# Four state-space layers and cross-attention on one core: moving GpSimd's and ScalarE's side work and the z projections to other steps of a software pipeline

### What is the reference?

```python
def mamba_block(x, ip_w, cw, cb, xp_w, dtp_w, dtp_b, A_log, Dp, op_w):
    xz = jnp.einsum('bsd,ed->bse', x, ip_w)
    xi, z = jnp.split(xz, 2, axis=-1)
    conv = depthwise_causal_conv(xi, cw) + cb          # 4 taps
    xi = silu(conv)
    dt, Bm, Cm = jnp.split(jnp.einsum('bse,fe->bsf', xi, xp_w), [DR_, DR_ + DS_], axis=-1)
    dt = jax.nn.softplus(jnp.einsum('bsr,er->bse', dt, dtp_w) + dtp_b)
    dA = jnp.exp(dt[..., None] * -jnp.exp(A_log))
    dBu = dt[..., None] * Bm[:, :, None, :] * xi[..., None]
    # h = dA * h + dBu along s;  y = sum over the states of h * C
    y = (ys + xi * Dp) * jax.nn.silu(z)
    return jnp.einsum('bse,de->bsd', y, op_w)
for l in range(4):
    h = h + mamba_block(rmsnorm(h, norm_w[l]), ...)
```

### What does the change do?

Pieces of side work stand at other steps of the same queues; no instruction is added or removed. On GpSimd the norm product goes from step 1 to 2, the residual from 19 to 21, the softplus product of the second group from 2 to 3, and for the next unit's first group the softplus product from 24 to 25 and the scaled input from 28 to 29 (the softplus sum stays at 26). The eight z chunks of TensorE and ScalarE stood at steps 19 and 24 to 30 and now stand at 24 to 31. ScalarE scales the skip tails and the skip diagonals after step 27 instead of 26.

```diff
-            **{23 + c: (("z", c),) for c in range(1, 2 * ET)}, 19: (("z", 0),)}
+            **{24 + c: (("z", c),) for c in range(2 * ET)}}
...
-                if s == 19 and not early(i, 1):
+                if s == 21 and not early(i, 1):
                     residual(i - 1)
-                if s == 1 and ahead:
+                if s == 2 and ahead:
                     norm(i + 1)
-                elif s == 2:
+                elif s == 3:
                     tail_times_w(i, 1)
                 elif s == 4:
                     plus_relu(i, p, 1)
                 elif s == 7:
                     scaled_input(i, p, 1)
                 if ahead:
-                    if s == 24:
+                    if s == 25:
                         tail_times_w(i + 1, 0)
                     elif s == 26:
                         plus_relu(i + 1, q, 0)
-                    elif s == 28:
+                    elif s == 29:
                         scaled_input(i + 1, q, 0)
...
-            elif s == 26:
+            elif s == 27:
                 skip_tails(k, p)
                 skip_diagonals(k)
```

### What did one profiled run look like?

One profiled execution on the slowest core, in us unless ns is written; L12 is line 12 of the kernel. 1 busy time (PEld: TensorE's weight loads), 2 busy tenths in 40 slices (PEclk: granted clock), 3 DMA queues, 4 the chain that ended last, 5 costly groups with the idle time before them and its releaser, 6 DMA issues. The chain is left out here.

```text
span 2397.1 us, 22947 instructions
## 1 busy us (share of the span) xinstructions
PE 2156.4 (90%) x6128; PEld 1103.1 (46%) x6128; DVE 2158.1 (90%) x2330; ACT 1614.8 (67%) x2651; POOL 1896.6 (79%) x1201
## 2 busy tenths in 40 slices
PE   7698989898999899998989898989899997778988
PEld 5344445454535454444445453535354543333333
DVE  2899999999999999999999999999999999975552
ACT  5777686859586868677686859586868685433432
POOL 0789898989999898989898989899998989940000
PEclk9899999899989999999999899999999998988999
DMA  4344433544354443443434344442543444410000
GB/s 124 142 144 154 158 136 136 184 142 159 113 193 158 138 156 136 171 154 138 168 138 159 139 144 173 148 154 105 198 158 140 158 140 158 147 35 0 9 9 18
DMA packets 89026, 319.75 MB, mean 133 GB/s; under 512 B 14720, under 2 KB 19264, under 8 KB 88896
## 3 DMA queue, kind: packets, MB, share of 16 engines
q1 hardware_dynamic: 86256, 318.23, 37.6%
q10 hardware_dynamic: 2640, 0.06, 0.1%
HBM read 314.97 MB, written 3.28 MB: 133 GB/s over the span
## 5 line engine op out<-in xcount | busy, mean ns | idle before, releaser
L416 POOL TENSOR_TENSOR arena<-arena 128x1152 f32<-128x1152 f32 x512 | 1349.4, 2635 | 186.4 <-DVE arena L848 186.3
L848 DVE TENSOR_TENSOR_SCAN arena<-arena,ps 128x576 f32<-128x576 f32 x1024 | 1332.5, 1339 | 8.6 <-PE ps L507 4.0
L507 PE MATMUL ps<-arena,ident 128*128 128x512 f32 x2048 | 1074.7, 639 | 115.8 <-POOL arena L416 112.9
L840 DVE TENSOR_TENSOR ps<-ps,arena 128x576 f32<-128x576 f32 x1024 | 720.6, 751 | 1.8 <-ACT ps L707 1.6
L507 PEld LDWEIGHTS ps<-arena,ident 128*128 128x128 f32 x2048 | 383.6, 199 | 506.5 <-issue 260.5
L699 ACT ACTIVATE arena<-dt,nega 128x575 f32<-128x575 f32 x512 | 379.6, 766 | 0.3
L699 ACT ACTIVATE arena<-arena,nega 128x575 f32<-128x575 f32 x512 | 377.5, 766 | 0.4
L497 PE MATMUL ps<-xn,w_in 128*128 128x288 f32 x1024 | 313.0, 433 | 16.2 <-ACT sz L603 9.3
L497 PEld LDWEIGHTS ps<-xn,w_in 128*128 128x128 f32 x1024 | 201.8, 201 | 188.6 <-issue 53.8
L465 PE MATMUL ps<-wexp,conv_diag 128*128 128x288 f32 x992 | 259.7, 405 | 0.0
L382 POOL TENSOR_TENSOR arena<-arena 128x128 f32<-128x128 f32 x512 | 236.8, 462 | 0.1
(11 more groups left out here) (161 smaller groups left out, 1893.0 us busy)
## 6 DMA issues: line engine op xcount, KB each, us to landing
arena<-bc_rows SPq DMA_DIRECT2D x512, 576.0 KB, 4.5
w_in<-in_w_dram SPq DMA_DIRECT2D x4, 1024.0 KB, 5.1
w_out<-out_w_dram SPq DMA_DIRECT2D x4, 512.0 KB, 3.9
arena<-w_dram SPq DMA_DIRECT2D x2, 1024.0 KB, 6.4
outT_dram<-arena SPq DMA_DIRECT2D x8, 256.0 KB, 2.0
h<-xT_dram SPq DMA_DIRECT2D x2, 768.0 KB, 9.0
bc_rows<-rstd SPq DMA_DIRECT2D x16, 72.0 KB, 1.6
h<-xT_dram SPq DMA_DIRECT2D x2, 256.0 KB, 5.6
```

The costliest lines, as they stand in the source:

```text
L416: nc.gpsimd.tensor_tensor(t[:], t[:], row, ALU.mult).then_inc(c_mul, 1)
L507: mm = nc.tensor.matmul(y_ps[:, lo:lo + MAIN], ident[:], st[s % SLOTS][:, e, 0:MAIN], start=n == 0, stop=n == NS - 1)
L840: nc.vector.tensor_tensor(dbu[:, at], u_ps[:, at], Bs[:, s % ROWS, :], ALU.mult).then_inc(dbu_ok, 1)
L848: nc.vector.tensor_tensor_scan(st[s % SLOTS][:, e, :], dA[s % SLOTS][:, e, :], dbu[:, T * e:T * e + T], 0.0, ALU.mult, ALU.add).then_inc(s ...
```

### How long did it take before?

| | before |
|---|---|
| median of 3 runs | 2397.97 us |
| lowest and highest | 2392.58 and 2399.03 us |
| profiled execution, its own time | 2398.93 us |
| its span in the profile | 2397.1 us |
| TensorE's granted clock, mean | 0.947 |
| busy: PE, DVE, ACT, POOL | 2156.4, 2158.1, 1614.8, 1896.6 us |
| scans on DVE (1024) | 1332.5 us, 1339 ns each |
| input products on DVE (1024) | 720.6 us, 751 ns each |
| products with C on POOL (512) | 1349.4 us, 2635 ns each |
| tail additions on POOL (512) | 236.8 us, 462 ns each |

### Faster or slower?

The edit hardly moved the run time (+0.36%).

| | before | after |
|---|---|---|
| median | 2397.96 us (10 runs) | 2406.36 us (10 runs) |
| lowest and highest | 2392.58, 2400.73 us | 2403.01, 2408.82 us |
| ratio to before, 95% interval | | 1.0036 [1.0027, 1.0044] |
| span of the profiled execution | 2397.1 us | 2406.6 us |
| mean granted TensorE clock | 0.947 | 0.953 |

A forecast was written before the change was run, and what follows sets the result against it. VectorE was taken to bound the kernel through sixteen units; 1.0 us of copy wait against 0.7 us won at the gate gave +0.3 to +0.6 us per 15 boundaries, some +6 us: 2404 us, range 2395 to 2412.

The forecast's parts named there:

- the gates inside a unit: VectorE's wait for the gate inside each unit, about 2 us (1.98), comes from TensorE's unmoved chunks and was expected to stay.
- the softplus product behind step 25's product with C: GpSimd's queue, no longer held by the softplus product's wait for ScalarE, starts and ends some 0.5 us earlier.
- the copy waits 1.0 us: At unit boundaries the scaled input would end at 1220.2, VectorE's copy was due at 1219.21, so it waits 1.0 us.
- the gates at unit ends give back 0.7 us each: At 15 unit ends, about 10 us of gate waits, estimated 0.7 us each; each shrinks by 0.4 to 1 us.
- norm, residual and z chunks fall into slack: The moved norm, residual and z chunks fall into slack and cost nothing.
- The rival: Later norm and residual smooth GpSimd's backlog, copy hardly waits, end gates' 10 us won: 2388 us; faster by over 0.3%: 0.12.

### Why was the prediction right?

The forecast was 2404 us, slower by 6 us; 2406.36 us was measured, slower by 8.4 us.

**The main cause.** GpSimd's scaled input for the next unit was moved from step 28 to 29, behind one more product with C and its tail addition. VectorE's copy of it at step 31, which had never waited, then waited 1.33 to 1.38 us at each of 15 unit boundaries, 20.3 us in all. The gates at unit ends, which had waited 10.3 us in 14 waits of 0.22 to 1.92 us before (the first of the 15 boundaries had none), no longer wait at all, because the copy's wait comes ahead of them and because GpSimd's queue ends 0.5 us earlier. Over twelve units the copies' waits are 7.2 us more than the gates' waits had been, and the units took 6.6 us longer: 0.55 us a unit, 8.3 us for 15. Proof: two kernels that kept the later norm, residual and softplus products but had the z chunks at their old steps took 2409.75 us with the scaled input at 29 and 2390.25 us with it at 28. That one place is worth 19.5 us by the medians and 16.4 us by the length of a unit in the traces, and without it the kernel is faster than before (ratio 0.9969 [0.9957, 0.9981]). With the scaled input alone moved in the kernel before, the time was 2416.09 us and the copies waited 24.5 us.

**Step: the gates inside a unit, which VectorE applies at step 17, stay at about 2 us.** Right: 1.98 us before, 2.04 us after.

**Step: the softplus product behind step 25's product with C lets GpSimd's queue start 0.5 us earlier.** Right. Before, it waited for ScalarE, 16.0 us in 12 waits over the units, and no such wait is left after. Counted from step 25's scans, the last product with C of the unit starts 28.51 us later instead of 29.05. On the kernel before, with the scaled input moved alone the time was 2416.09 us, and with the softplus product moved as well 2411.68 us; the gain goes into a shorter wait of the copy (24.5 us down to 19.9).

**Step: the copy waits 1.0 us, which is 3.0 us of GpSimd's work put ahead of the scaled input, less the 0.5 us won and the 1.5 us by which it had been early.** The mechanism was right, the size a quarter too small: 1.35 us on average. In the unit that was read VectorE had stopped for 0.32 us before a scan at step 27, which made the copy due 0.3 us later; after the change there is no such stop, and that is the whole miss in that unit (1.34 us). Nor was it a typical unit: before, the scaled input had ended 0.80 to 1.65 us ahead of the copy at 14 of the 15 boundaries (2.41 us at the first), 1.32 us in the mean of all and 1.50 us there. A term that is multiplied by 15 should be read from several of the 15.

**Step: the gates at unit ends give back 0.7 us each, because GpSimd's queue ends earlier.** The size was right: 10.3 us in 14 waits were there, and all of it went. The reason was only a part of it. In the kernel with the z chunks, the skip products and the scaled input at their old steps, where no copy waits, the gates at unit ends still waited 4.1 us, so the earlier queue accounts for 6.2 us; the rest went because the copy's wait had already held VectorE back. With the scaled input alone moved, and no gain in the queue, the copy's wait hid nearly all of them (two waits of 0.19 us were left). A net of 0.3 to 0.6 us a unit was forecast, 0.55 us was measured; the middle terms, 1.0 less 0.7, would have given 0.3 us and 4.5 us in all, so the forecast of 6 us owes some of its nearness to the rounding up.

**Step: norm, residual and z chunks fall into slack and cost nothing.** Right for the change as a whole, wrong as a reason. The z chunks and the skip products alone, moved in the kernel before, made it 2469.29 us, 71 us slower; within the change they cost nothing that can be seen (ratio 1.0036 with them moved, 1.0047 with them put back). What they do depends on the place of the scaled input, with norm, residual and softplus products moved in all four kernels (the kernel before took 2397.96 to 2398.40 us beside each of them):

| | scaled input at 28 | scaled input at 29 |
|---|---|---|
| z chunks at 19 and 24 to 30, skip products after 26 | 2390.25 us | 2409.75 us |
| z chunks at 24 to 31, skip products after 27 | 2423.72 us | 2406.36 us |

The last z chunk at step 31 stands behind step 29's sums in TensorE's queue. If the scaled input comes before step 29's product with C, those sums start late, the chunk comes late, and ScalarE stands 4.38 us in front of it; behind it in ScalarE's queue are two table loads of 1.28 us, the gate's activation of 2.12 us and the squares that the next norm begins with. With the scaled input at 29 the sums of step 29 are early, and the chunk is there while ScalarE waits for the scaled input anyway. ScalarE in the changed kernel, from its copy of the scaled input over the last z chunk to the squares and the norm's factors:

```profile
1224.91 1.03 ACT L707 ACTIVATE ps<-arena 128x1024 f32<-128x1024 f32 x1 [1.91 <-POOL arena L405]
...
1226.54 0.39 ACT L603 ACTIVATE sz<-ps 128x288 f32<-128x288 f32 x1
...
1232.34 1.16 ACT L618 ACTIVATE xn<-h 128x1152 f32<-128x1152 f32 x1
...
1237.97 1.44 ACT L626 ACTIVATE xn<-rstd,par 128x576 f32<-128x576 f32 x2
```

The squares start 11.15 us after the second scan of step 31 begins in the first case (1113.24 against 1102.09), 7.2 us after it in the second (1232.34 against 1225.11), and 6.45 us after it in the kernel before. So the later z chunks are harmless only with the later scaled input, and that one costs the copy's wait. The skip products moved with the z chunks in all of these kernels; that the chunks carry the cost is read from ScalarE's stop in front of the last of them, and no run moves them alone. The norm's move to step 2 was not tested alone either. In the changed kernel the norm's factors were ready at 1239.41, while GpSimd was free for the norm at step 1 at about 1237.9, so there it would have waited some 1.5 us, an estimate; at step 2 it started at 1242.26 and waited for nothing. With the z chunks and the skip products alone moved and the norm at step 1, GpSimd stood 6.88 us for the factors.

The Trainium skill, "ScalarE: Activation LUTs", section "What ACT_TABLE_LOAD costs", puts a load at about 1283 ns and the whole switch, with a drain, at about 2.66 us. The trace agrees on the load (1.28 us), but not on the whole: in the changed kernel with the scaled input alone put back, the activation ahead of the load ended at 1108.50, the load ran from 1108.52 and the next activation started at 1109.81, so a switch cost 1.3 us here, and the measurement decides.

**The rival: the later norm and residual leave the copy hardly any wait, and the gates at unit ends are won, for 2388 us.** It did not come, since the copies waited 20.3 us. GpSimd's new order without the scaled input's move, and with the z chunks and skip products at their old steps, gave 2390.25 us.

Still open: whether the z chunks, the norm and the residual give back some of the loss within the change. With only the first group's softplus product and the scaled input moved the ratio was 1.0056 [1.0043, 1.0068] against 1.0036 [1.0027, 1.0044] for the whole change; the traces of both show nearly the same waits of the copy (19.9 and 20.3 us). With only the z chunks and the skip products left out it was 1.0047 [1.0034, 1.0059].

### What carries over to other kernels?

In an in-order queue shared by work with different deadlines, moving one piece behind another delays it by the other's full length: compare its new end with the moment its consumer asks for it, over several repetitions, and count what the new wait hides farther on. Places in the queues of different engines act together: pieces that cost nothing with another piece at its new step (the z chunks here, moved with the skip products) can cost 33 us with it at its old one, so undoing one part of a tuned set of moves does not show what that part is worth; put back the group that belongs together. When a change of several moves comes out near zero, look for one move that costs and others that win: here 16 to 19.5 us were lost in one place, and GpSimd's other moves together were worth 8 us.

### What did the runs show of the hardware?

TensorE's clock fell at most unit boundaries, in the kernel before too, right after the idle time that TensorE has there ahead of step 29's sums. Stretches of those sums with their granted clock: first in the changed kernel with the scaled input alone put back to step 28 (2423.72 us, the last z chunk at 31), then in the kernel before at two of its boundaries (stretch, busy time and instructions, granted clock, DMA share and GB/s):

```profile
1102.90:1106.40 3.50, 3.45 (x5) 0.56 0.71 248
```

```profile
1220.30:1222.40 2.10, 1.98 (x4) 1.00 0.51 193
1348.20:1350.20 2.00, 1.93 (x3) 0.59 0.47 177
```

The same four matmuls took 3.46 us at a granted clock of 0.56 in the mean and 1.98 us at 1.00. All three stretches came after an idle time of 2.6 us of TensorE (2.63, 2.64 and 2.62 us), so the length of that one gap does not tell them apart, and what does stays open. In the kernel before the four sums took 1.98 us at 6 of the 15 boundaries and the clock fell at the others; with the scaled input alone put back they took some 3.5 us at 14 of 15. The fall itself is thus nothing new. What differs is what stands behind these sums in the queue: in the kernel before the last z chunk is already done, and with it at step 31 behind late sums it comes later by the 1.5 us that the lower clock costs them. The Trainium skill, "TensorE: Matmul & The Clock Gate", section "What's actually happening", says that the array's clock is at 1.2 or 2.4 GHz by how busy the engine has been recently; means of 0.56 and 0.59 agree with the lower level for nearly all of these stretches. Over the whole execution the granted clock was 0.930 and 0.925 in the two kernels that took 2423.72 and 2469.29 us, against 0.947 before and 0.956 in the fastest.
